# Second normalisation fed from PSUM with centred fc weights; X1 summed later

## What was changed

`fc` now makes the centred X1 at once: the identity times D (the centred X), plus N and y times wfc whose output mean has been subtracted (`center_fc`, once, on VectorE), in 64x64 tiles of 192 columns, twelve for a chunk. The two halves of the channels' rows are crossed for every other 192 columns, in `center 0` and back in `fc`. ScalarE squares and copies straight from that PSUM bank, with the centred bias. The `center` steps of the second normalisation and the VectorE step `fc` are gone. X1 itself is computed again by TensorE after the second root (`x1`), moved to T by ScalarE, and added to X by GpSimd; it is needed only by the residual behind the experts. Chunks 3 to 5 are one batch.

```diff
-LN_BANK = [[6, 7, 5, 0, 1, 6], [7, 6, 7, 6, 7, 5]]
-BATCHES = [[[0], [1, 2], [3, 4, 5]], [[0, 1, 2], [3, 4], [5]]] + [[[0, 1, 2], [3, 4, 5]]] * 3
+LN_BANK = [[6, 7, 5, 0, 1, 6], [4, 0, 5, 6, 7, 5]]
+D1_BANK = [6, 6, 6, 6, 6, 2]
+X1_BANK = [2, 0]
+HALFBANK = BANK // 2
+BATCHES = [[[0], [1, 2], [3, 4, 5]], [[0, 1, 2], [3, 4, 5]]] + [[[0, 1, 2], [3, 4, 5]]] * 3
 ROWS_AT = [0, 3, 6, 6, 6]
-SUMS_BANK = [[6, 7, 0], [7, 6, 5]]
+SUMS_BANK = [[6, 7, 0], [1, 1]]
...
 ORDER = {
     "PE": """
-        unread 9, center 0 0, center 0 1, root 0 0, center 0 2, center 0 3, spread 0 0, root 0 1, amplify 0, center 0 4, center 0 5, spread 0 1, spread 0 2,
+        unread 9, center 0 0, center_bias, center 0 1, root 0 0, center 0 2, center 0 3, spread 0 0, root 0 1, amplify 0, center 0 4, center 0 5, spread 0 1, spread 0 2,
...
-        products 2 1, amplify 4, products 2 2, fc 0, fc 1, spread_l1 2, spread_l1 3, l1 4, products 2 3, products 3 0, amplify 5, products 3 1, products 3 2,
-        products 3 3, center 1 0, center 1 1, fc 2, products 4 0, l1 5, products 4 1, products 4 2, center 1 2, products 4 3, fc 3, products 5 0, products 5 1,
-        root 1 0, products 5 2, products 5 3, spread_l1 4, spread 1 0, spread_l1 5, spread 1 1, spread 1 2, fc 4, fc 5, center 1 3, center 1 4, center 1 5,
-        root 1 1, root 1 2, warm 2, spread 1 3, spread 1 4, unread 3, spread 1 5, warm 2, route_logits, warm 2, route_loads, warm 2, route_picks, warm 4,
+        products 2 1, amplify 4, products 2 2, fc 0, spread_l1 2, spread_l1 3, l1 4, products 2 3, fc 1, products 3 0, amplify 5, products 3 1, products 3 2,
+        products 3 3, fc 2, products 4 0, l1 5, products 4 1, products 4 2, products 4 3, fc 3, products 5 0, products 5 1,
+        root 1 0, products 5 2, products 5 3, spread_l1 4, spread 1 0, spread_l1 5, spread 1 1, fc 4, spread 1 2, fc 5,
+        root 1 1, x1 0, x1 1, spread 1 3, spread 1 4, spread 1 5, x1 2, x1 3, x1 4, x1 5, warm 2, route_logits, warm 2, route_loads, warm 2, route_picks, warm 4,
...
     "ACT": """
-        constants, moments 0 0, root 0 0, moments 0 1, moments 0 2, moments 0 3, root 0 1, amplify 0, moments 0 4, moments 0 5, root 0 2, amplify 1, amplify 2,
-        l1 0, l1 1, products 0 3, amplify 3, products 1 3, fc 0, fc 1, amplify 4, l1 2, l1 3, products 2 3, amplify 5, products 3 3, fc 2, fc 3, moments 1 0,
-        moments 1 1, moments 1 2, l1 4, l1 5, root 1 0, products 4 3, products 5 3, fc 4, fc 5, moments 1 3, moments 1 4, moments 1 5, root 1 1, root 1 2,
+        constants, moments 0 0, root 0 0, moments 0 1, moments 0 2, moments 0 3, root 0 1, amplify 0, center_bias, moments 0 4, moments 0 5, root 0 2, amplify 1, amplify 2,
+        l1 0, l1 1, products 0 3, amplify 3, products 1 3, fc 0, fc 1, amplify 4, l1 2, l1 3, moments 1 0, products 2 3, amplify 5, moments 1 1, products 3 3, fc 2, fc 3,
+        moments 1 2, l1 4, l1 5, moments 1 3, root 1 0, products 4 3, products 5 3, fc 4, fc 5, square 1 4, copy 1 4, square 1 5, copy 1 5, root 1 1,
+        x1 0, x1 1, x1 2, x1 3, x1 4, x1 5,
...
     "DVE": """
...
-        l1 1, shifted 4, shifted 5, spread 0 5, shifted 6, shifted 7, l1_split 0, shifted 8, shifted 9, l1_split 1, spread_l1 0, l1 2, shifted 10, shifted 11, shifted 12, shifted 13,
+        l1 1, shifted 4, shifted 5, spread 0 5, shifted 6, shifted 7, l1_split 0, shifted 8, shifted 9, center_fc, l1_split 1, spread_l1 0, l1 2, shifted 10, shifted 11, shifted 12, shifted 13,
...
-        shifted 25, fc 0, l1_split 2, fc 1, l1_split 3, l1 4, shifted 26, shifted 27, shifted 28, shifted 29, shifted 30, shifted 31, shifted 32, spread_l1 2, spread_l1 3, shifted 33,
-        shifted 34, shifted 35, shifted 36, shifted 37, fc 2, shifted 38, shifted 39, shifted 40, l1 5, shifted 41, shifted 42, shifted 43, shifted 44, l1_split 4,
-        shifted 45, shifted 46, l1_split 5, shifted 47, root 1 0, fc 3, spread_l1 4, spread 1 0, spread_l1 5, spread 1 1, spread 1 2, fc 4, fc 5, center_w2, root 1 1, root 1 2,
+        shifted 25, l1_split 2, l1_split 3, l1 4, shifted 26, shifted 27, shifted 28, shifted 29, shifted 30, shifted 31, shifted 32, spread_l1 2, spread_l1 3, shifted 33,
+        shifted 34, shifted 35, shifted 36, shifted 37, shifted 38, shifted 39, shifted 40, l1 5, shifted 41, shifted 42, shifted 43, shifted 44, l1_split 4,
+        shifted 45, shifted 46, l1_split 5, shifted 47, root 1 0, spread_l1 4, spread 1 0, spread_l1 5, spread 1 1, spread 1 2, center_w2, root 1 1,
...
+        N1 = gB_odd[:, 0:COLS]
+        T = moved[:, :, :, :].rearrange("p s a n -> p (s a n)")[:, 0:COLS]
+        fcsum = sb("fcsum", [128, 2])
+        wfc_less = sb("wfc_less", [128, 2, CH])
+        bfc_less = sb("bfc_less", [128, 1])
...
-                elif i == 1:
-                    pe.wait_ge(x1_done, c + 1)
-                    k = same_bank(1, c)
-                    if k is None:
-                        pe.wait_ge(LN[0]["normed"], max(k for k in range(NCH) if ln_bank(0, k) == ln_bank(1, c)) + 1)
-                    elif batch_of(1, k) == batch_of(1, c):
-                        pe.wait_ge(LN[1]["squared"], k + 1)
-                        pe.wait_ge(LN[1]["copied"], k + 1)
-                    else:
-                        pe.wait_ge(LN[1]["normed"], k + 1)
...
-                pe.matmul(psum(ln_bank(i, c)), E("center"), X[:, chunk(c)], start=True, stop=True).then_inc(LN[i]["centered"], 1)
+                if i == 0:
+                    for j in range(2):
+                        at = slice(j * HALFBANK, (j + 1) * HALFBANK)
+                        mm = pe.matmul(PS[:, ln_bank(0, c), at], E("center")[:, 64 * j:64 * j + 128], X[:, c * BANK + at.start:c * BANK + at.stop],
+                                       start=True, stop=True, skip_group_check=True)
+                    mm.then_inc(LN[0]["centered"], 1)
+                else:
+                    pe.matmul(psum(ln_bank(i, c)), E("center")[:, 0:128], X[:, chunk(c)], start=True, stop=True).then_inc(LN[i]["centered"], 1)
+
+            def center_bias():
+
+                pe.wait_ge(first_ld, 16)
+                pe.matmul(PS[:, 4, 0:1], E("center")[:, 0:128], E("bfc"), start=True, stop=True).then_inc(bias_mm, 1)
+
+            def crossed(bank, w, src, c, start, stop):
+
+                for j in range(2):
+                    for half in range(2):
+                        q = slice(64 * half, 64 * half + 64)
+                        o = 64 * (half ^ j)
+                        a = c * BANK + j * HALFBANK
+                        mm = pe.matmul(PS[o:o + 64, bank + j, 0:HALFBANK], w[q], src[q, a:a + HALFBANK], start=start, stop=stop, skip_group_check=True)
+                return mm
...
-                pe.wait_ge(amp_done, 2 * NCH)
+                pe.wait_ge(x1_part, NCH)
...
+                if i == 1:
+                    pe.wait_ge(y_scaled, (4, NCH)[b])
...
+                if i == 1:
+                    if c < 2:
+                        pe.wait_ge(y_copied, c + 5)
+                    elif c == 2:
+                        pe.wait_ge(y_scaled, 5)
+                    elif c == 5:
+                        pe.wait_ge(LN[1]["normed"], 3)
...
-                    pe.wait_ge(x1_done, c - 1)
+                    pe.wait_ge(y_scaled, c - 1)
+                if c == NCH - 1:
+                    pe.wait_ge(LN[1]["rooted"], 1)
...
             def fc(c):
 
                 pe.wait_ge(y_act, c + 1)
-                pe.matmul(psum(FC_BANK[c % 2]), E("wfcx"), N[:, chunk(c)], start=True, stop=False)
-                pe.matmul(psum(FC_BANK[c % 2]), E("wfcy"), yraw[:, chunk(c)], start=False, stop=True).then_inc(fc_mm, 1)
+                pe.wait_ge(fc_less, 2)
+                pe.wait_ge(LN[0]["copied"], c + 1)
+                if c == 0:
+                    pe.wait_ge(LN[0]["normed"], NCH)
+                    pe.wait_ge(gram_done, 2 * GT)
+                elif c < NCH - 1:
+                    pe.wait_ge(LN[1]["squared"], c)
+                    pe.wait_ge(LN[1]["copied"], c)
+                else:
+                    pe.wait_ge(l1_max, NCH)
+                    pe.wait_ge(amp_done, 2 * NCH)
+                crossed(D1_BANK[c], E("ident64"), D, c, True, False)
+                crossed(D1_BANK[c], wfc_less[:, 1, :], N, c, False, False)
+                crossed(D1_BANK[c], wfc_less[:, 0, :], yraw, c, False, True).then_inc(LN[1]["centered"], 1)
+
+            def x1(c):
+
+                bank = X1_BANK[c % 2]
+                pe.wait_ge(LN[1]["copied"], NCH)
+                pe.wait_ge(LN[1]["normed"], 2)
+                pe.wait_ge(LN[1]["rooted"], 2)
+                if c > 1:
+                    pe.wait_ge(x1_part, c - 1)
+                w = E("wfc").rearrange("p (k o) -> p k o", k=2)
+                crossed(bank, w[:, 1], N, c, True, False)
+                crossed(bank, w[:, 0], yraw, c, False, True).then_inc(x1_mm, 1)
...
 
                 act.wait_ge(LN[i]["centered"], c + 1)
+                if i == 1:
```

(73 more changed lines are left out.)

## The program it belongs to

```python
def _ln_c(v, eps=1e-06):   # over the 64 channels
    m = jnp.mean(v, axis=1, keepdims=True)
    s = jnp.var(v, axis=1, keepdims=True)
    return (v - m) / jnp.sqrt(s + eps)
...
# _L0_conv_ref(x0, ...)
    x = relu(bn(einsum('bchw,oc->bohw', x0, w11)))
    x = x / max(sum(abs(x), axis=1), L1_EPS)
    gram = x[:, iu0] * x[:, iu1]
    y = relu(bn(einsum('bphw,op->bohw', gram, w12)))
    cat = jnp.concatenate((y, x0), axis=1)
    return jnp.einsum('bchw,oc->bohw', cat, wfc) + bfc[None, :, None, None]
...
x = x + _L0_conv_ref(_ln_c(x), ...)                 # X1
t = _to_tokens(x)
t = t + _L0_ffn_ref(_ln_t(t), ...)                  # second normalisation, router, experts
x = _from_tokens(t, x)
x = x + _L1_conv_ref(_ln_c(x), L1_conv_w)
t = _to_tokens(x)
t = t + _L1_ffn_ref(_ln_t(t), ...)                  # second mixture of experts
```

## Where the time went without the edit

| | before |
|---|---|
| median of 3 runs | 285.26 us (283.24 to 285.52) |
| the profiled execution: its time / its span | 282.76 us / 280.9 us |
| TensorE busy | 265.7 us, 95% |
| VectorE busy | 159.7 us, 57% |
| ScalarE busy | 144.0 us, 51% |
| GpSimd busy | 34.6 us, 12% |
| granted TensorE clock, mean | 0.996 |

### Profiler output for the unedited kernel

The page is one execution under the profiler, slowest core; times in us unless marked ns, Lnnn a source line. Parts: engine busy times, 40 slices in busy tenths (PEclk is TensorE's granted clock), DMA queues, the critical chain, the costliest instruction groups (busy, mean ns, idle before and its releaser), DMA issues.

```text
span 280.9 us, 6497 instructions
## 1 busy us (share of the span) xinstructions
PE 265.7 (95%) x2480; PEld 134.8 (48%) x2480; DVE 159.7 (57%) x365; ACT 144.0 (51%) x231; POOL 34.6 (12%) x76
## 2 busy tenths in 40 slices
PE   8899899999899898999999999999999999999993
PEld 6564333345665455756356333423444444444672
DVE  5576987786753284556744357594343444344444
ACT  3643342535358656047613545554566656666671
POOL 6224545500026200000000000000000000000000
PEclk9999999999999999999999999999999999999998
DMA  7826878670000000000007991000968800800010
GB/s 188 296 61 172 223 204 231 205 272 0 0 2 1 2 1 2 2 0 2 0 13 174 210 201 21 0 0 13 206 132 164 174 2 1 182 7 2 0 41 21
DMA packets 11694, 24.10 MB, mean 86 GB/s; under 512 B 2608, under 2 KB 4528, under 8 KB 11536
## 3 DMA queue, kind: packets, MB, share of 16 engines
q1 hardware_dynamic: 9936, 19.20, 28.0%
q0 software_dynamic: 1328, 3.84, 5.5%
q10 hardware_dynamic: 400, 0.66, 0.9%
HBM read 14.74 MB, written 1.33 MB: 57 GB/s over the span
## 4 chain that ended last, share of the span: by engine, by line
PE 74%; DVE 13%; issue 4%; ACT 4%; DMA 2%; DVEq 1%; SPq 1%; ACTq 0%
PE PS L793 21%; PE PS L771 20%; PE PS L735 6%; PE PS L610 5%; PE PS L508 4%; PE PS L562 3%; DMA X<-x_in 2%; PE PS L708 2%; PE PS L542 2%; PE PS L690 2%; PE PS L599 2%; DVE h L1128 2%; PE PS L575 2%; DVE D L1305 1%; ACT Q L834 1%
## 5 line engine op out<-in xcount | busy, mean ns | idle before, releaser
L771 PE MATMUL PS<-N,late 64*64 64x512 f32 (+1 forms) x640 | 71.3, 550 | 0.7 <-ACT amp L936 0.5
L936 ACT ACTIVATE h<-PS,late 128x1024 f32<-128x1024 f32 (+1 forms) x40 | 39.1, 1024 | 29.0 <-PE PS L771 29.0
L936 ACT ACTIVATE amp<-PS,late 128x1024 f32<-128x1024 f32 (+1 forms) x40 | 39.1, 1025 | 29.1 <-PE PS L771 29.1
L771 PEld LDWEIGHTS PS<-N,late 64*64 64x64 f32 x640 | 26.3, 132 | 35.1 <-issue 33.7
L793 PE MATMUL PS<-h,late 64*64 64x512 f32 (+1 forms) x320 | 35.1, 548 | 0.9 <-DVE D L1305 0.9
L793 PE MATMUL PS<-amp,late 64*64 64x512 f32 (+1 forms) x320 | 35.3, 548 | 0.0
L1305 DVE SCALAR_TENSOR_TENSOR D<-PS,late,moved 128x512 f32<-128x512 f32 (+1 forms) x24 | 14.8, 658 | 30.5 <-PE PS L793 23.0
L1305 DVE SCALAR_TENSOR_TENSOR D<-PS,late,gB_odd 128x512 f32<-128x512 f32 x16 | 11.3, 747 | 27.3 <-PE PS L793 27.2
L1311 DVE TENSOR_TENSOR X<-D,X 128x512 f32<-128x512 f32 (+1 forms) x40 | 25.3, 633 | 2.1
L406 POOL DMA_DIRECT2D moved<-amp x40 | 19.7, 497 | 21.9 <-DMA moved<-amp 13.9
L834 ACT ACTIVATE Q<-PS 128x384 f32<-128x384 f32 x24 | 11.6, 490 | 20.8 <-PE PS L508 20.7
(11 more groups left out here) (154 smaller groups left out, 288.5 us busy)
## 6 DMA issues: line engine op xcount, KB each, us to landing
gB_odd<-gates_hbm SPq DMA_DIRECT2D x4, 1024.0 KB, 13.5
moved<-amp SPq DMA_DIRECT2D x40, 96.0 KB, 3.3
moved<-amp POOLq DMA_DIRECT2D x35, 96.0 KB, 3.0
moved<-gates_hbm SPq DMA_DIRECT2D x4, 512.0 KB, 7.9
moved<-gates_hbm SPq DMA_DIRECT2D x2, 1024.0 KB, 9.7
late<-late_in SPq DMA_DIRECT2D x1, 1860.0 KB, 7.4
moved<-gates_hbm SPq DMA_DIRECT2D x4, 256.0 KB, 5.0
mix<-mix_in SPq DMA_DIRECT2D x1, 897.0 KB, 9.3
```

The costliest lines, as they stand in the source:

```text
L771: mm = pe.matmul(PS[64 * r:64 * r + 64, 2 * ring(n) + half, 0:w], L("w1")[rows, u:u + 64], N[rows, a:a + w], start=True, stop=True, skip_g ...
L936: act.activation(h2[n // 2 % 2][:, 2 * (n % 2):2 * (n % 2) + 2, 0:w], pair(ring(n), w), ACT.Gelu, bias=L("b1")[:, BLOCKS * g + b:BLOCKS * ...
```

## Timing with the edit

The edit cost 1.4% of the run time.

The changed kernel takes 289.39 us (median of 4 runs, 287.14 to 291.88), the kernel before 285.39 us beside it (283.24 to 285.60). The ratio is 1.0139, with a 95% interval of 1.0094 to 1.0184: slower by 1.4%. Ratios compare only the fast runs of two kernels taken side by side, so they are not exactly the quotient of the medians. The profiled execution took 288.81 us, span 287.0 us. The profiled execution of before took 282.76 us, less than any of its timed runs, so the two spans differ by 6.1 us and the medians by 4.0.

What follows compares the result with a forecast made beforehand. The prediction took the chain of waits up to the routing logits, then one chain on TensorE, as the bound. Gains of 3.3 us at the logits and 0.5 us earlier total 3.8 us, giving 281.4 us, range 279.3 to 284.0.

Steps and rivals of the forecast that it cites:

- The gain of the new normalisation: Second normalisation, between the 1x1 products and the router: a single last reciprocal at 67.8 us, 4.2 us earlier than 72.04.
- The cost of a 64x64 matmul: TensorE's fc: a 192-column tile takes 0.041 us, twelve per chunk 0.5 us, against 0.65 + 0.65 + 0.33 before.
- X1 ahead of the logits: ScalarE's table load and six X1 evictions precede the routing logits: logits at 72.2 us against 75.46, so 3.3 us gained.
- The stage before: Ahead of the second normalisation, VectorE loses its 0.62 us fc eviction six times: 0.5 us credited.
- The strongest way to slower: TensorE waits 1.5 us at each of fc 1 to 4, plus 1 us for X1: 288.5 us; slower by over 1%: 0.07.
- The rest of the kernel keeps the difference: The rest of the kernel is one chain on TensorE, which keeps the total gain of 3.8 us.

## Review

### Why the prediction was wrong

The prediction was 281.4 us (279.3 to 284.0) against 285.26, with 0.66 for faster by over 1%; the kernel came out at 289.39, slower by 1.4%. The main cause is the second computation of X1, which stands between the channel sums and the routing logits: with it the logits start 3.9 us behind the sums, in the kernel before 0.3 us, and with X1 left out alone the changed kernel takes 284.47 us, ratio 0.9957. The second cause is two holes in TensorE's work in the 1x1 product stage, of 2.1 and 1.2 us, behind which its clock was at 1.2 GHz for 3.4 us each; with the holes filled by idle matmuls the kernel takes 286.01 us, ratio 1.0064. In the profiles the two weigh about the same, 3.5 and 3.1 us; that X1 comes first rests on the medians. With both out the kernel takes 282.84 us, ratio 0.9980 (0.9945 to 1.0014): of the 2.7 us that the new normalisation gains, 1.5 us are then lost again ahead of the first batch's rows, as that profile has it.

The 6.0 us by which the logits come late in the profile are made up so: +1.2 up to the first product matmul, +0.5 from there to fc 0, +3.1 behind the two holes, +0.4 for the rest of the product stage, -2.7 for the new normalisation, +3.5 for X1 ahead of the logits.

- The gain of the new normalisation: forecast as the last reciprocal 4.2 us earlier. The mechanism held, the size was smaller. Counted from the first batch's statistics rows, the last reciprocal starts 6.4 us later instead of 10.0, so 3.5 us are gained; but behind it three chunks are spread and normalised instead of one (3.9 us to the sums instead of 3.1), and up to the sums 2.7 us are left. Squaring and copying chunk 4 does overlap chunk 5's matmuls, and one batch has one reciprocal of 0.95 us in place of two.
- The cost of a 64x64 matmul: this term was mis-sized. The forecast took the 0.110 us of busy time per record of the profile as that of a matmul, but a float32 matmul of the program stands as two records (one `fc` is twelve matmuls and x24). Twelve tiles of 192 columns were put at 0.5 us; counted rightly the same row (64x64 tiles of 512 columns) gives 24 x 0.110 x 192/512 = 0.99 us, and the trace has 1.14 to 1.18. Against 1.63 us for fc and centring before, a chunk saves 0.5 us instead of 1.1, and X1 then costs 0.77 more: in all, TensorE has more to do for a chunk and not less.
- X1 ahead of the logits: forecast as ScalarE's time alone (table load 1.3, six passes 2.7, fillers 0.5 us), with the logits at 72.2. This is the step that failed. In the order of the table TensorE computes chunks 2 to 5 of X1 only behind the spreads, at 0.8 us each, and ScalarE's passes of 0.58 us alternate with them, as a chunk may be written only when ScalarE has read the one before the last. From the end of the root on ScalarE to the logits it took 81.47 - 73.64 = 7.8 us; the forecast had 4.5 us. Of the 3.3 us more, 1.75 are two waits of ScalarE for TensorE's matmuls, which the forecast did not have; the rest are mainly passes of 0.58 instead of 0.45 us and fillers of 1.1 instead of 0.5 us. With only the matmuls of X1 kept, the logits are 2.7 us behind the sums, so TensorE's share is 2.3 of the 3.5 us added and ScalarE's 1.2.
- The stage before: 0.5 us were credited for six VectorE evictions of 0.62 us less. It lost 5.1 us instead, the second step that failed. The forecast looked at which engine has less to do, and not at what stood in the gaps of TensorE: fc 1 and the centring of two chunks had filled its waits for VectorE and ScalarE. Filled again, the clock stayed at 2.4 GHz from 28 to 62 us in the profile, and the stretch from fc 0 to the first batch's rows took 24.0 us instead of 27.1. The Trainium skill, "TensorE: Matmul & The Clock Gate", section "HAM oscillation — how this bites in real kernels", describes bursts between waits that run at the low clock, and takes the extra time as half the time spent there. By that, the estimate for 6.9 us at the low clock is 3.4 us; the 3.1 us measured come near it. The medians are less clear: 0.75% with X1 in place, and nothing measurable with X1 left out.
- What else delays the stage: in the profile with the holes filled the first batch's rows still come 1.7 us later than before. The first product is 0.6 to 1.3 us late in the profiles of the new kernels. Most of that stands already at the first spread, at 10.7 to 11.5 us instead of 10.3, where the first two chunks have waited for a transfer and have been centred in two matmuls each instead of one; the bias that ScalarE centres at 14.65 comes later and adds some 0.2 us. The centring of the fc weights on VectorE is some 0.5 us at 30.2. None of these steps was moved by itself in a run, so their shares are argued, not shown.
- The strongest way to slower, as forecast, was TensorE waiting for the pair of banks at fc 1 to 4, 288.5 us. The time came near that, by another way, and so by luck: no wait for that pair of banks shows in the trace. It shows one hole at the place from which fc 1 was moved and one for the ScalarE pass that fc 2 needs, and 3.5 us for X1 instead of the 1 us granted there.
- The rest of the kernel keeps the difference: this held. From the first expert matmul to the end it is 199.5 us before and 199.6 after.

### What to carry to other kernels

Work taken off one path and computed again elsewhere must be placed with all its engines: here X1 looked like ScalarE time beside VectorE's, and was TensorE time directly ahead of the next step that the whole kernel waits for. Before a step is removed, look at what it filled: where an engine's waits were covered by it, the wait comes back. The wait alone may cost nothing, but on TensorE the clock may go with it, and that did cost here. Look also at what a filler waits for: here two of them waited for the last pass on X1 and stood ahead of the logits, whose own matmul waits for neither. And count how many records one instruction of the program leaves before a price per record is used.

### What the runs showed of the hardware

TensorE's clock fell to 1.2 GHz behind holes as short as 2.13 and 1.18 us, in a stage where it was otherwise busy, and stayed there about 3.4 us though work had resumed. Not every execution does it behind both holes. With X1 left out the clock fell only behind the first, for 3.4 us. With only the matmuls of X1 kept, and with X1 put between the router's steps, it fell only behind the first too, but for 6.8 us. What it costs is seen from fc 0 to the first batch's rows, the same steps in all these profiles but for the fillers: 24.0 us with the fillers in and the clock at 2.4 GHz throughout, 25.6 with 3.4 us at the low level, 26.8, 26.8 and 27.1 with 6.8, 6.8 and 6.9 us. In the execution where the clock did not fall behind the second hole, that hole of 1.18 us cost nothing: from fc 2 to fc 3 it took 5.29 us, as with the hole filled.

With the last chunks of X1 placed between the router's steps, a VectorE step on an 8x8 tile of SBUF, 0.16 us before, took 0.64 us while GpSimd added a tile of 128x384, and a cast of 8x2, also 0.16 us before, took 0.91; both ended with that addition. A copy of 64x128 took 1.00 us instead of 0.22 in the same way. Other steps were not held up: a reduction of 8x8 in SBUF took its usual 0.15 us in the middle of an addition, and a reciprocal that reads PSUM its usual 0.20. The Trainium skill, "GPSIMD Engine Reference", section "1. Specifications", says that GpSimd shares its SBUF interfaces with VectorE, with contention where the VectorE instruction runs in a two-port mode or has two SBUF inputs. The steps that were held up have one SBUF tensor as input each, which would fit the first of those cases, though no run here shows the mode; the Max8 at 80.32, when GpSimd was idle, took its usual 0.16 us.
